# Two layer norms centred by matrices instead of by means and shifts

### Which function is being tuned?

```python
def _layernorm(x, axis=-1, eps=1e-05):
    m = jnp.mean(x, axis=axis, keepdims=True)
    v = jnp.var(x, axis=axis, keepdims=True)
    return (x - m) / jnp.sqrt(v + eps)

# inside _L2_gnn_ref
out = h @ W2.T + b2
out = _batchnorm(out, g2, be2)
# inside _L3_gnn_ref
return Y @ W_out.T

x = _layernorm(x + _L0_gnn_ref(...), axis=-1)
x = _layernorm(x + _L1_gnn_ref(...), axis=-1)
x = _layernorm(x + _L2_gnn_ref(...), axis=-1)
x = _layernorm(x + _L3_gnn_ref(...), axis=-1)
```

### What was edited?

A matrix, the identity less 1/128 in every element, is made once at the start. The turn of the third layer's output multiplies by it instead of transposing with the identity, and W_out is turned by the same matrix, so that what is added to X has rows of mean zero; X itself has them already from the norm before. The rows then need no mean and no shift: the sum of the half means (the product into `a`) and the shifts are gone, ScalarE applies the fourth norm with a scale alone, and VectorE applies the third norm with one product per batch, 128x512 elements with the scale broadcast, where VectorE and ScalarE shared it by pieces. VectorE's share of the fourth norm is one product per batch too. The third norm no longer uses ScalarE.

```diff
@@ -224,6 +224,8 @@
                 low_part(pool, Ll[:, c, :], L[:, c, :], Lh[:, c, :]).then_inc(S["ll_done"], 1)
             for k, value in enumerate(sh.const_values):
                 pool.memset(sh.const[:, k, :], value).then_inc(S["memsets"], 1)
+            pool.wait_ge(S["idn"], 1)
+            pool.tensor_scalar(sh.centre[:, :], sh.ident[:, :], -1.0 / P, None, ALU.add)
             pool.wait_ge(S["at_done"], 1)
             table = d["adj"].rearrange("s (t o) -> (s t) o", o=1)
             for k in range(K):
@@ -1196,8 +1198,10 @@
                 n = ring["wt", i]
                 begin(n)
                 pe.wait_ge(S["aw_in" if i else "bw_in"], 48 if i else 32)
-                for k in range(3 if i else 2 * J):
+                for k in range(2 if i else 2 * J):
                     ins = pe.transpose(bank(n)[:, k * P:(k + 1) * P], bn["aw" if i else "wn"][:, k, :], sh.ident[:, :])
+                if i:
+                    ins = pe.matmul(bank(n)[:, 2 * P:3 * P], bn["aw"][:, 2, :], sh.centre[:, :], start=True, stop=True)
                 ins.then_inc(S["ring_mm"], 1)
 
             def aggregate(b, c):
@@ -2033,13 +2037,12 @@
         va = sb("va", [P, QB, K, D])
         vah = sb("vah", [P, QB, K, D], F32R)
         val = sb("val", [P, QB, K, D], F32R)
-        norms = [(sb(f"n{k}work", [P, 3, NB * C]), sb(f"n{k}scale", [P, NB * C]), sb(f"n{k}shift", [P, NB * C]))
-                 for k in (3, 4)]
+        norms = [(sb(f"n{k}work", [P, 2, NB * C]), sb(f"n{k}scale", [P, NB * C])) for k in (3, 4)]
...
@@ -2049,8 +2052,8 @@
             return [("z", 0), ("z", 1), ("T", 0), ("z", 2), ("s3", 0), ("v3", 0), ("p3", 0), ("T", 1), ("z", 3), ("s3", 1),
-                    ("sh3", 0), ("ap3", 0), ("v3", 1), ("p3", 1), ("T", 2), ("busy", 0), ("z", 4), ("xs", 0), ("xl", 0), ("s3", 2),
-                    ("sh3", 1), ("ap3", 1), ("v3", 2), ("p3", 2), ("xs", 1), ("xl", 1), ("T", 3), ("s3", 3), ("v3", 3), ("p3", 3)]
+                    ("ap3", 0), ("v3", 1), ("p3", 1), ("T", 2), ("busy", 0), ("z", 4), ("xs", 0), ("xl", 0), ("s3", 2),
+                    ("ap3", 1), ("v3", 2), ("p3", 2), ("xs", 1), ("xl", 1), ("T", 3), ("s3", 3), ("v3", 3), ("p3", 3)]
...
-                items += [("sh3", 2), ("ap3", 2), ("xs", 2), ("sh3", 3), ("ap3", 3)]
+                items += [("ap3", 2), ("xs", 2), ("ap3", 3)]
             else:
-                items += [("xs", 3)] * (k == 1) + [("sh3", i) for i in ready] + [("ap3", k + 3)] * (k + 3 < NB)
+                items += [("xs", 3)] * (k == 1) + [("ap3", k + 3)] * (k + 3 < NB)
...
@@ -2227,7 +2223,8 @@
                 begin_dve(("T", n))
                 for c in range(C):
                     cols = slice(c * P, (c + 1) * P)
-                    ins = pe.transpose(dve_bank(("T", n))[:, cols], tmp[:, n % QB, cols], sh.ident[:, :])
+                    ins = pe.matmul(dve_bank(("T", n))[:, cols], tmp[:, n % QB, cols], sh.centre[:, :], start=True,
+                                    stop=True)
                 ins.then_inc(S["pe_dve"], 1)
 
...
             def split_x(n):
                 if n >= 2:
                     act.wait_ge(S["pe_act"], act_ring["G", n - 2] + 1)
-                act.wait_ge(S["x3_dve"], n + 1)
-                act.wait_ge(S["x3_act"], n + 1)
+                act.wait_ge(S["x3_done"], n + 1)
                 act.activation(by_chunk(XH[:, n % 2, :]), xb(n), ACT.Copy).then_inc(S["xh_done"], 1)
...
-            def apply(n, k, chunks):
-                act.wait_ge(S[f"shift{k}"], group_of((GROUPS3, GROUPS4)[k - 3], n) + 1)
+            def apply(n, chunks):
+                act.wait_ge(S["root4"], group_of(GROUPS4, n) + 1)
                 for c in chunks:
                     row, i = sh.X[:, c, n, :], C * n + c
-                    ins = act.activation(row, row, ACT.Identity, bias=norms[k - 3][2][:, i:i + 1],
-                                         scale=norms[k - 3][1][:, i:i + 1])
+                    ins = act.activation(row, row, ACT.Copy, scale=norms[1][1][:, i:i + 1])
                 return ins
 
...
-            def row_stats(item):
+            def row_stats(item, groups):
                 dve.wait_ge(S["dve_free"], dve_ring[item] + 1)
-                return norm.take_stats(dve, item[1])
-
-            def variances(rows, work):
-
+                ins = norm.take_stats(dve, item[1])
+                if any(item[1] + 1 == b1 for _, b1 in groups):
+                    link(ins)
+
+            def mean_squares(k, groups, g):
+
+                rows = slice(C * groups[g][0], C * groups[g][1])
                 stats = norm.stats[:, rows, :]
-                a, b, c = (work[:, k, rows] for k in range(3))
+                b, c = (norms[k - 3][0][:, i, rows] for i in range(2))
                 dve.tensor_tensor(b, stats[:, :, 1], stats[:, :, 4], ALU.subtract)
-                dve.scalar_tensor_tensor(c, stats[:, :, 2], D * EPS, stats[:, :, 5], ALU.add, ALU.add)
-                link(dve.tensor_tensor(a, stats[:, :, 1], stats[:, :, 4], ALU.add))
+                link(dve.scalar_tensor_tensor(c, stats[:, :, 2], D * EPS, stats[:, :, 5], ALU.add, ALU.add))
                 link(dve.scalar_tensor_tensor(b, b, 0.25, b, ALU.mult, ALU.mult))
-                return dve.scalar_tensor_tensor(b, c, 1.0 / D, b, ALU.mult, ALU.add)
-
-            def rows_of(groups, g):
-                return slice(C * groups[g][0], C * groups[g][1])
-
-            def shifts(k, g, rows):
-                work, scale, shift = norms[k - 3]
-                dve.wait_ge(S[f"root{k}"], g + 1)
-                dve.scalar_tensor_tensor(shift[:, rows], work[:, 0, rows], -0.5, scale[:, rows], ALU.mult, ALU.mult)\
-                    .then_inc(S[f"shift{k}"], 1)
+                dve.scalar_tensor_tensor(b, c, 1.0 / D, b, ALU.mult, ALU.add).then_inc(S[f"var{k}"], 1)
 
...
-            def apply(n, k, chunks):
-                for c in chunks:
-                    row, i = sh.X[:, c, n, :], C * n + c
-                    ins = dve.tensor_scalar(row, row, norms[k - 3][1][:, i:i + 1], norms[k - 3][2][:, i:i + 1],
-                                            ALU.mult, ALU.add)
-                return ins
+            def apply(n, k, groups, chunks):
+                dve.wait_ge(S[f"root{k}"], group_of(groups, n) + 1)
+                rows = sh.X[:, chunks.start:chunks.stop, n, :]
+                scale = norms[k - 3][1][:, C * n + chunks.start:C * n + chunks.stop]
+                return dve.tensor_tensor(rows, rows, scale.unsqueeze(2).broadcast_to([P, len(chunks), D]), ALU.mult)
 
...
+                    mean_squares(k, (GROUPS3, GROUPS4)[k - 3], n)
                 elif kind == "ap3":
-                    dve.wait_ge(S["shift3"], group_of(GROUPS3, n) + 1)
-                    apply(n, 3, chunks3(n)[0]).then_inc(S["x3_dve"], 1)
+                    apply(n, 3, GROUPS3, range(0, C)).then_inc(S["x3_done"], 1)
...
             def roots(k, groups, g):
-                work, scale, _ = norms[k - 3]
+                work, scale = norms[k - 3]
                 rows = slice(C * groups[g][0], C * groups[g][1])
                 pool.wait_ge(S[f"var{k}"], g + 1)
-                pool.tensor_tensor(scale[:, rows], work[:, 1, rows], sh.const[:, sh.ROOT, 0:rows.stop - rows.start],
+                pool.tensor_tensor(scale[:, rows], work[:, 0, rows], sh.const[:, sh.ROOT, 0:rows.stop - rows.start],
                                    ALU.pow).then_inc(S[f"root{k}"], 1)
 
```

More of the change, by code:

```diff
@@ L2040, in phase_attention @@
         norm = sh.norm
-        names = ("z_done", "pe_dve", "dve_free", "pe_act", "act_free", "sc_mm", "own", "var3", "root3", "shift3",
-                 "var4", "root4", "shift4", "x3_dve", "x3_act", "xh_done", "xl_done", "lr_done", "sc_done", "sd_done", "ex_done",
+        names = ("z_done", "pe_dve", "dve_free", "pe_act", "act_free", "sc_mm", "own", "var3", "root3",
+                 "var4", "root4", "x3_done", "xh_done", "xl_done", "lr_done", "sc_done", "sd_done", "ex_done",
                  "soft", "va_done", "va_hi", "va_lo", "x4_dve", "x4_act", "stored")
@@ L2118, in slot @@
             for i, (b0, b1) in enumerate(GROUPS4):
-                if b1 == m - 2:
-                    items += [("sh4", i)]
                 if b0 <= m - 2 - (b1 - b0) < b1:
@@ L2128, in drain @@
                      ("R", 7), ("at", 3), ("vh", 11), ("ec", 3), ("vl", 11), ("p4", 1), ("dn", 3), ("va", 12), ("ap4", 3)]
-            weighted = [("P", 8), ("P", 9), ("s4", 7), ("R", 8), ("sh4", 1), ("ap4", 4), ("vh", 12), ("S", 11), ("R", 9), ("vl", 12),
+            weighted = [("P", 8), ("P", 9), ("s4", 7), ("R", 8), ("ap4", 4), ("vh", 12), ("S", 11), ("R", 9), ("vl", 12),
                         ("va", 13), ("s4", 8), ("v4", 2), ("P", 10), ("p4", 2), ("S", 12), ("vh", 13), ("s4", 9), ("R", 10),
                         ("vl", 13), ("va", 14), ("ap4", 5), ("P", 11), ("S", 13), ("vh", 14), ("s4", 10), ("R", 11),
[1 row of a table removed]
[1 row of a table added]
                         ("vh", 15), ("s4", 11), ("R", 12), ("vl", 15)]
```

(24 more changed lines are left out.)

### What does the profiler show before the change?

The page is one execution under the profiler, slowest core; times in us unless marked ns, Lnnn a source line. Parts: engine busy times, 40 slices in busy tenths (PEclk is TensorE's granted clock), DMA queues, the critical chain, the costliest instruction groups (busy, mean ns, idle before and its releaser), DMA issues. The chain is left out here.

```text
span 994.9 us, 14572 instructions
## 1 busy us (share of the span) xinstructions
PE 933.1 (94%) x5202; PEld 801.6 (81%) x5202; DVE 664.6 (67%) x1628; ACT 546.2 (55%) x1136; POOL 311.3 (31%) x289
## 2 busy tenths in 40 slices
PE   7999998999999999999999999899989999978993
PEld 5689987899998898998889899788778974556773
DVE  7665444445647657665755775598887877788867
ACT  2042314764636565554656564557677648475667
POOL 3011222331233234223323333224333230155663
PEclk9999999999999999999999999999999999999998
DMA  8040011001010100101010010301010000000014
GB/s 227 2 82 22 2 43 64 22 22 43 1 44 1 43 22 1 43 2 43 1 43 22 3 42 1 125 1 56 14 39 22 1 1 1 0 1 1 1 43 127
DMA packets 33994, 31.62 MB, mean 32 GB/s; under 512 B 8450, under 2 KB 28034, under 8 KB 33924
## 3 DMA queue, kind: packets, MB, share of 16 engines
q1 hardware_dynamic: 32900, 30.64, 10.0%
q10 hardware_dynamic: 960, 0.07, 0.1%
q0 software_dynamic: 64, 0.00, 0.0%
HBM read 22.83 MB, written 7.87 MB: 31 GB/s over the span
## 5 line engine op out<-in xcount | busy, mean ns | idle before, releaser
L1368 ACT ACTIVATE gates<-psum,gbias 128x256 f32<-128x256 f32 (+2 forms) x312 | 159.2, 565 | 70.5 <-PE psum L67 66.1
L65 PE MATMUL psum<-LS,WI 128*128 128x256 f32 (+2 forms) x312 | 104.1, 334 | 8.8 <-ACT gates L1368 6.2
L78 POOL TENSOR_TENSOR LS<-A,LS 128x512 fp32r<-128x512 f32 (+2 forms) x44 | 48.6, 1105 | 177.5 <-ACT LS L1353 177.4
L67 PE MATMUL psum<-LS,WI 128*128 128x256 f32 (+2 forms) x312 | 102.9, 330 | 0.0
L66 PE MATMUL psum<-LS,WI 128*128 128x256 f32 (+2 forms) x312 | 102.9, 330 | 0.0
L78 POOL TENSOR_TENSOR LS<-Hodd,LS 128x512 fp32r<-128x512 f32 (+2 forms) x44 | 48.3, 1097 | 153.2 <-ACT LS L1353 153.2
L78 DVE TENSOR_TENSOR yl<-psum,yh 128x512 fp32r<-128x512 f32 x58 | 39.6, 689 | 65.5 <-ACT yh L1310 43.9
L78 POOL TENSOR_TENSOR XSl<-X,XSh 128x512 fp32r<-128x512 f32 x32 | 43.0, 1344 | 107.0 <-ACT XSh L1305 107.0
L65 PE MATMUL psum<-B2h,LT2h 128*128 128x256 f32 x256 | 72.7, 284 | 1.0 <-DVE X L1481 1.0
L65 PEld LDWEIGHTS psum<-LS,WI 128*128 128x128 f32 x312 | 59.2, 190 | 17.4 <-POOL LS L78 10.2
L67 PE MATMUL psum<-B2h,LT2l 128*128 128x256 f32 x256 | 72.4, 283 | 0.0
(11 more groups left out here) (379 smaller groups left out, 2699.8 us busy)
## 6 DMA issues: line engine op xcount, KB each, us to landing
WI<-lstm_weights SPq DMA_DIRECT2D x14, 512.0 KB, 3.6
WH<-lstm_weights SPq DMA_DIRECT2D x11, 512.0 KB, 4.6
X<-in_x SPq DMA_DIRECT2D x16, 256.0 KB
out<-X SPq DMA_DIRECT2D x16, 256.0 KB, 2.3
lstm_weights<-WI SPq DMA_DIRECT2D x4, 512.0 KB, 3.2
lstm_weights<-WH SPq DMA_DIRECT2D x3, 512.0 KB, 2.7
A<-in_adj SPq DMA_DIRECT2D x4, 256.0 KB, 4.4
z_A<-in_adj SPq DMA_DIRECT2D x1, 1024.0 KB, 5.3
```

The lines of the kernel that those rows point to most:

```text
L65: pe.matmul(out, lhs[0], rhs[0], start=start, stop=False)
L67: return pe.matmul(out, lhs[1], rhs[0], start=False, stop=stop)
L78: return eng.tensor_tensor(out, full, high.bitcast(F32), ALU.subtract)
L1368: act.activation(gates[:, gate, 0:n], sh.psum[:, gate, 0:n], ACT.Tanh if gate == G else ACT.Sigmoid, bias=gbias[:, p_ - 1, gate:gate + 1]) ...
```

### What were the times without the change?

| what | us |
|---|---|
| median of the timed runs | 994.72 |
| span of the profiled execution | 994.9 |
| TensorE busy | 933.1 (94%) |
| VectorE busy | 664.6 (67%) |
| ScalarE busy | 546.2 (55%) |
| GpSimd busy | 311.3 (31%) |

### Faster or slower?

Change in run time: -0.42%.

The changed kernel takes 991.33 us (990.03 to 992.82, five runs) against 995.22 us for the kernel before in the same runs (994.46 to 996.85). The ratio is 0.9958, with a 95% interval of 0.9946 to 0.9971: 4.2 us less.

What follows compares the result with a forecast made beforehand. VectorE was taken to head the chain of waits until about 931 us, then TensorE's backlog to bound; 2.7 us from VectorE, 1.8 from ScalarE's pieces and 0.4 from the shift, about 5 us, gave 989.7 us, range 985.5 to 993.5.

Steps and rivals of the forecast that it cites:

- the tail: End of the last phase: twenty ScalarE pieces without bias give 1.8 us, the vanished shift 0.4 us more.
- VectorE bounds the stretch before TensorE's backlog: Last phase: VectorE heads the chain of waits until about 931 us; TensorE works off a backlog from 931 to 955 us.
- the wait for GpSimd moves to the product: Third norm: most of a shift's 1.06 us is waiting for GpSimd; some 5.4 us of it moves to the products.
- VectorE works 5.4 us less in the third norm: Pieces 13.3, shifts 6.4, sums and narrow shifts about 2 us go; products 10.9 and moved waits 5.4 us come.
- half of VectorE's saving reaches the end: Last phase: of VectorE's gain of about 5.4 us, 2.7 us shortens the kernel, since TensorE limits the middle.
- the turn costs nothing: Turn of the third layer's output on TensorE: count and shape stay, nothing expected from the centring matrices.
- The slower side: Third norm: sixteen products each wait 1.3 us, VectorE has 10 us more work, kernel takes 999 us; slower 0.07.

### Why the prediction came out near, and which steps of it missed

The forecast was 989.7 us, 5 us less; 991.33 us were measured, 4.2 us less by the ratio, within the range of 985.5 to 993.5. The forecast was made of 2.7 us for VectorE's shorter work, 2.2 us in the tail, and nothing for the turn, TensorE's step that brings the third layer's output into rows. The total was near partly by luck: VectorE saved half of what was forecast, nearly all of that arrived and not half, and the turn had a cost. So the steps are judged one by one. "First part" is the last phase up to the reciprocal of the third of its four softmax groups; it ends with a backlog of 23.5 us in which TensorE is busy throughout.

**The main cause of the gain is that VectorE no longer computes the shifts and sums of means of the third norm.** With these alone left out of the kernel before, and a tile of zeros in the shifts' place, it took 991.50 us against 995.51, 4.1 us less by the ratio, and the first part took 89.01 us instead of 93.55. With the bias operands left out too it took 989.05 us, 6.5 us less, and 87.57 us in the first part. VectorE, which heads the chain of waits there, was busy 76.65 us in the first part before, and 70.56 and 69.22 us in these two. A shift is expensive because it waits while GpSimd subtracts, as here in the kernel before (start, length):

```profile
889.69 1.30 POOL L78 TENSOR_TENSOR aXL<-X,aXH 128x512 fp32r<-128x512 f32 x1
889.75 1.26 DVE L2414 SCALAR_TENSOR_TENSOR n3shift<-n3work,n3scale 128x8 f32<-128x8 f32 x1 [0.93 <-POOL n3scale L2500]
```

A shift of the same size in the fourth norm, while GpSimd made no such subtraction, took 0.16 us. Without a shift the pieces also start straight behind GpSimd's root; no run separates that shorter way from VectorE's saved time.

**That VectorE bounds the stretch before TensorE's backlog, and that the backlog lets nothing through, was right.** The backlog took 23.50 us before and 23.48 after, and 23.49 with the third norm's shifts, sums and biases left out.

**That the wait for GpSimd moves to the product was right, and the product was priced too low.** It was put at 0.68 us plus 5.4 us of waits in all, 16.3 us for the sixteen; it measured 1.13 us each, 17.9 us.

**That VectorE works 5.4 us less in the third norm missed: it was half of that.** In the first part VectorE's busy time fell from 76.65 to 73.98 us, by 2.7 (61.20 and 15.45 us ahead of and in TensorE's backlog before, 58.20 and 15.78 after). (Over the whole last phase it fell by 4.9, but 2.3 of that came back with the fourth norm as before.) What was taken away had been put at 21.7 us and is 21.9 by its rows: the pieces 12.2 and not 13.3, since they overlap one another, the shifts 7.0, the sums 2.7. The product is 1.6 us over its price. By the rows 4.0 us are left; the rest of the gap is not traced, but rows count operations that overlap twice, and the small operations of the norm do overlap (0.17 us long, the next begun 0.08 us behind).

**That half of VectorE's saving reaches the end missed too, the other way.** The first part came out 2.4 us shorter for 2.7 us less work. With shifts and sums alone left out, 6.1 us less work gave 4.5 us, three quarters, in two traces in which the gather was slow alike. TensorE limits the middle once the backlog has begun. Ahead of it TensorE was idle for 10 of 70 us before, and with the longer turn for 3.2 of 67.7. Nor are the 2.4 us VectorE's alone: they hold the turn's cost, and a gain in clock, as eight gather products took 3.03 us before and 1.91 after. So the forecast of 2.7 us for this term, against 2.4, was near by misses that cancel.

**That the turn costs nothing missed.** The prediction said that the turn keeps its count and shape. It doubled: an fp32 product of 128 columns is two instructions where the transpose was one, and the turn's row went from 64 instructions and 10.9 us to 128 and 18.0 us. The hint stood in the trace before the change, where the projection of the edges makes 32 calls of fp32 products of the same width:

```profile
L2250 PE MATMUL psum<-z_aWT,aZ 128*128 128x128 f32 x64 | 9.7, 274 | 0.0
```

With products put into the kernel before, it took 998.04 us, 2.2 us more than before by the ratio (1.2 to 3.2). With transposes put back the changed kernel took 990.09 us, 1.2 us less, a difference within the noise of the times.

**The one product per batch gives time back as well.** With the third norm shared by pieces again, but scaled alone, the changed kernel took 989.34 us, 2.0 us less. VectorE then spends 13.8 us and not 17.9 on the norm, because ScalarE, which mostly waited, does 35 of the 64 pieces. So the change as a whole is a gain of about 6 us in the third norm, some of it clock, of which the turn and the product give back part. In traces the first part is 3.6 us longer in the changed kernel than with the third norm's shifts, sums and biases alone left out (91.15 against 87.57). The product is 1.4 us of that (89.77 with shared pieces), and the other 2.2 us lie between two kernels that both share the pieces and differ in the first part chiefly by the turn (89.77 against 87.57). Put back alone, the transposes gave only 1.25 us, since in that trace the gather was slow, 3.51 us.

**The tail was right in kind and too large.** It is what lies behind the first part, and was put at 1.8 us for twenty pieces of ScalarE without a bias and 0.4 us for the vanished shift, 2.2 us. Behind that reciprocal of the third group the kernel gained 1.6 us, from 39.90 to 38.32 us, and the changed kernel with the fourth norm as before took 992.76 us, 1.4 us more, and 39.94 us there. The piece did shrink as forecast: 483 to 389 ns, 94 ns for the 90 forecast. The Trainium skill, in "ScalarE: Activation LUTs" (its section "What ACT_TABLE_LOAD costs"), says that each per-partition pointer operand adds about 93 ns to an ACTIVATE; the trace agrees. The last 24 pieces took 7.45 us instead of 9.43, 2.0 us less, but only 0.4 us of it reached the end. These are the changed kernel's last pieces on VectorE and its last stores (start, length):

```profile
983.31 0.42 DVE L2431 TENSOR_TENSOR X<-X,n4scale 128x256 f32<-128x256 f32 x1 [0.16 <-POOL n4scale L2474]
...
984.03 1.60 SPq L2208 DMA_DIRECT2D out<-X  x2
```

ScalarE is done at 984.01 us, the issue of the last store begins at 984.8 and ends at 985.6, and the run ends at 988.8. Between 984 and 988 us the DMA engines are busy throughout, by the windows of the changed kernel (last but one number, the DMA share):

```profile
984.00:986.00 2.00, 0.00 (x0) 0.00 (x0) 0.00 (x0) 0.01 (x1) 0.00 (x0) 0.50 1.03 288
986.00:988.00 2.00, 0.00 (x0) 0.00 (x0) 0.00 (x0) 0.00 (x0) 0.00 (x0) 0.50 0.99 275
```

Before, ScalarE was done at 991.69 us, the store issued by 992.13, and the end was at 994.9, so that the end came 3.2 us behind ScalarE, and 4.8 us after the change. As I read it, the last batches become ready closer together with faster pieces and their stores queue: the limit passed from ScalarE to the stores. No run took the stores away, so this last point is read from the two traces only.

**The slower side did not come.** It put the kernel at 999 us, with 1.3 us of wait for every product; on average the product took 0.45 us more than VectorE's addition of the same size (1.13 against 0.68). Its 999 us also left out the gain in the tail, which the forecast had counted.

### What carries over to other kernels?

On an engine that heads the chain, count the small dependent operations and the waits that they meet before the wide ones: ten shifts and ten sums of 4 or 8 columns gave 4.1 us here when they were left out of the third norm. When arithmetic is moved into a matrix that replaces a transpose, look up in the profile how many instructions a plain fp32 product of that width has, since the count doubled here and the cost came off the gain. Merging pieces that two engines shared into one operation on the busier engine is a separate decision, to be timed by itself; here the kernel took 2.0 us less without it.

### What did the runs show of the hardware?

A transpose and an fp32 product with the same operands differ by two in time as well as in count. Four transposes hold TensorE 0.44 us, from their start to that of the next operation; this is the kernel before:

```profile
904.76 0.60 PE L2230 MATMUL psum<-ident,A 128*128 128x128 f32 x4
905.20 0.60 PE L2247 MATMUL psum<-aZ,z_aWT 128*128 128x256 f32 x2
```

The same turn as products holds it 0.89 us, in the changed kernel:

```profile
907.87 1.06 PE L2226 MATMUL psum<-centre,A 128*128 128x128 f32 x8
908.76 0.60 PE L2244 MATMUL psum<-aZ,z_aWT 128*128 128x256 f32 x2
```

The granted clock fell to its lower level, 1.2 of 2.4 GHz, for some microseconds between 900 and 917 us in four of the eight traces. Before each fall TensorE had waited for one VectorE operation: 2.06 us in the kernel before, 1.33 with the transposes put back into the changed kernel, 1.57 with products put into the kernel before, 1.50 with zeros in place of the shifts. In the kernel before the clock fell some 2 us later, so that eight gather products took 3.03 us. In three of the four traces without a fall, the changed kernel's among them, the wait at that place was 0.24 to 0.42 us. In the fourth, with the shifts, sums and biases left out, it was 1.42 us, longer than the 1.33 that a fall followed, so the length of this one wait does not decide it. The windows of the kernel before are:

```profile
907.00:910.00 3.00, 1.39 (x9) 0.90 (x10) 2.07 (x11) 1.69 (x4) 1.80 (x2) 1.00 0.00 0
910.00:913.00 3.00, 3.00 (x11) 2.35 (x11) 2.96 (x9) 0.49 (x1) 1.22 (x1) 0.64 0.00 0
```

The low clock cost the gather 1.1 to 1.7 us in these traces, so a single trace's difference of that size says little. The length of the turn, transposes or products, did not settle it: in the kernel before the fall came with both, in the changed kernel with transposes and not with products.
